# Input gates of an eight-layer model: weights held on four column groups, and a reordered input phase

### What is the reference?

```python
def _layernorm(x, axis=-1, eps=1e-05):
    m = jnp.mean(x, axis=axis, keepdims=True)
    v = jnp.var(x, axis=axis, keepdims=True)
    return (x - m) / jnp.sqrt(v + eps)
...
    def _L0_xattn_ref(q, k, v, igate_kernel, igate_bias, fgate_kernel, fgate_bias, rms_scale):
...
        gate_in = jnp.concatenate((q, k, v), axis=-1)
        ig = (gate_in @ igate_kernel + igate_bias).swapaxes(-1, -2)[..., None]
        fg = (gate_in @ fgate_kernel + fgate_bias).swapaxes(-1, -2)[..., None]
...
        h = jax.vmap(jax.vmap(_mlstm_head))(qh, kh, vh, ig, fg)
...
    x = x + _L0_xattn_ref(_layernorm(x, axis=-1), ctx_1024, ctx_1024, L0_xattn_igate_kernel, L0_xattn_igate_bias, L0_xattn_fgate_kernel, L0_xattn_fgate_bias, L0_xattn_rms_scale)
```

### What was edited?

The gate weights are padded from 8 to 32 columns and become the loaded weight, once for each of four groups of 32 columns of the array; for each group four sequences (512 columns) move at once, and the groups write four strips of 32 partitions of one bank. Sixteen sequences fill a bank. The gates come out with the gate on partitions, so each bank is copied to SBUF (bank 0 by ScalarE, bank 1 by VectorE) and turned back with four transposes; the bias sum reads the turned banks in four pieces. The products of the first sixteen sequences stand between the sixth and the seventh group of turned tiles. The sum of the two context weights moves from behind VectorE's first measure to behind the third measure and the second normalisation. GpSimd builds three masks before its roots, and the quad mask from 16 narrow columns and one broadcast product. In the next phase the semaphore counts and bank numbers follow (not shown).

```diff
@@ ... @@
+def columns_of_batches(T, R, bank, r, w, first=True, last=True, x=None):
+
+    x = R.XNT if x is None else x
+    for j in range(4):
+        b = 16 * r + 4 * j
+        mm = T.matmul(bank[32 * j:32 * j + 32, :], w[:, 0:32], x[:, b:b + 4, :].rearrange("p b t -> p (b t)"),
+                      start=first, stop=last)
+    return mm
+
+
+def of_tokens(bank, n):
+
+    return bank[:, :].rearrange("p (i j e) -> p j i e", i=4, j=4)[:, :, :, 0:n]
+
+
+def in_turn(ap):
+
+    return ap.rearrange("p (j i) e -> p j i e", j=4)
@@ -223,12 +243,13 @@
         m = Memory(nc, ctx, "in")
         stats, mean_var, var, rstd = (m.sb("stats", B, 6), m.sb("mean_var", B, 2), m.sb("var", B), m.sb("rstd", B))
         xn = m.sb("xn", 2, N, D)
-        gate_kv = m.sb("gate_kv", 8)
+        gate_kv, gatesT = m.sb("gate_kv", 32), m.sb("gatesT", 2, 512)
         x_in = [m.sem(f"x_in{c}") for c in range(PARTS)]
         ctx_in, made, gate_w = m.sem("ctx_in"), m.sem("made"), m.sem("gate_w")
         measured, gathered, var_ready, rstd_ready, xn_ready, turned, stored = (
             m.sem(n) for n in ("measured", "gathered", "var_ready", "rstd_ready", "xn_ready", "turned", "stored"))
-        gates_done = m.sem("gates_done")
+        gates_done, gates_turned = m.sem("gates_done"), m.sem("gates_turned")
+        gates_copied = [m.sem(f"gates_copied{r}") for r in range(2)]
         with nc.Block() as block:
             @block.sync
             def _(sp):
@@ -247,6 +268,19 @@
 
                 link(nc.gpsimd.affine_select(out=R.ident[:, :], in_=R.ones[:, :], compare_op=ALU.is_equal, fill=0.0,
                                              base=0, pattern=[[1, P]], channel_multiplier=-1))
+                link(nc.gpsimd.affine_select(out=R.upto[:, :], in_=R.ones[:, :], compare_op=ALU.is_ge, fill=0.0,
+                                             base=0, pattern=[[1, P]], channel_multiplier=-1))
+
+                link(nc.gpsimd.memset(R.future[:, :], 0.0))
+                link(nc.gpsimd.affine_select(out=R.future[:, :], in_=R.future[:, :], compare_op=ALU.is_ge, fill=1e30,
+                                             base=0, pattern=[[1, P]], channel_multiplier=-1))
+
+                link(nc.gpsimd.memset(R.head_of4[:, :, :], 1.0))
+                link(nc.gpsimd.affine_select(out=R.head_of4[:, :, :], in_=R.head_of4[:, :, :], compare_op=ALU.is_ge,
+                                             fill=0.0, base=0, pattern=[[-32, 4], [0, P]], channel_multiplier=1))
+                link(nc.gpsimd.affine_select(out=R.head_of4[:, :, :], in_=R.head_of4[:, :, :], compare_op=ALU.is_ge,
+                                             fill=0.0, base=31, pattern=[[32, 4], [0, P]], channel_multiplier=-1))
+
                 for c in range(PARTS):
                     part = slice(c * N, (c + 1) * N)
                     pool.wait_ge(var_ready, c + 1)
@@ -254,29 +288,16 @@
                         .then_inc(rstd_ready, 1)
 
 
-                link(nc.gpsimd.affine_select(out=R.upto[:, :], in_=R.ones[:, :], compare_op=ALU.is_ge, fill=0.0,
-                                             base=0, pattern=[[1, P]], channel_multiplier=-1))
-
-                link(nc.gpsimd.memset(R.future[:, :], 0.0))
-                link(nc.gpsimd.affine_select(out=R.future[:, :], in_=R.future[:, :], compare_op=ALU.is_ge, fill=1e30,
-                                             base=0, pattern=[[1, P]], channel_multiplier=-1))
-
-                link(nc.gpsimd.memset(R.head_of4[:, :, :], 1.0))
-                link(nc.gpsimd.affine_select(out=R.head_of4[:, :, :], in_=R.head_of4[:, :, :], compare_op=ALU.is_ge,
-                                             fill=0.0, base=0, pattern=[[-32, 4], [0, P]], channel_multiplier=1))
-                link(nc.gpsimd.affine_select(out=R.head_of4[:, :, :], in_=R.head_of4[:, :, :], compare_op=ALU.is_ge,
-                                             fill=0.0, base=31, pattern=[[32, 4], [0, P]], channel_multiplier=-1))
-
-                link(nc.gpsimd.memset(R.head_of_quad[:, :, :], 0.0))
-                for g in range(4):
-                    for j in range(4):
-
-                        link(nc.gpsimd.affine_select(out=R.pick[:, :], in_=R.ones[:, :], compare_op=ALU.is_ge, fill=0.0,
-                                                     base=-(32 * g + 8 * j), pattern=[[0, P]], channel_multiplier=1))
-                        link(nc.gpsimd.affine_select(out=R.pick[:, :], in_=R.pick[:, :], compare_op=ALU.is_ge, fill=0.0,
-                                                     base=32 * g + 8 * j + 7, pattern=[[0, P]], channel_multiplier=-1))
-                        link(nc.gpsimd.tensor_tensor(R.head_of_quad[:, j, :], R.head_of_quad[:, j, :], R.pick[:, :],
-                                                     ALU.add))
+                band, head = R.pick[:, 0:16], R.pick[:, 16:20]
+                link(nc.gpsimd.affine_select(out=band, in_=R.ones[:, 0:16], compare_op=ALU.is_ge, fill=0.0, base=0,
+                                             pattern=[[-8, 16]], channel_multiplier=1))
+                link(nc.gpsimd.affine_select(out=band, in_=band, compare_op=ALU.is_ge, fill=0.0, base=7,
+                                             pattern=[[8, 16]], channel_multiplier=-1))
+                link(nc.gpsimd.tensor_tensor(head, R.pick[:, 0:4], R.pick[:, 4:8], ALU.add))
+                for g in (2, 3):
+                    link(nc.gpsimd.tensor_tensor(head, head, R.pick[:, 4 * g:4 * g + 4], ALU.add))
+                link(nc.gpsimd.tensor_tensor(R.head_of_quad[:, :, :], bcast_mid(R.ones[:, :], 4), bcast_last(head, P),
+                                             ALU.mult))
 
             @block.vector
             def _(dve):
@@ -306,38 +327,49 @@
 
                 for c in range(PARTS):
                     measure(c)
-                    if c == 0:
-
+                    if c:
+                        normalise(c - 1)
+                    if c == 2:
                         R.arrived(dve, "gate_w")
                         V.tensor_tensor(gate_kv[:, :], R.gate_w[:, 1, :], R.gate_w[:, 2, :], ALU.add) \
                             .then_inc(gate_w, 1)
-                    else:
-                        normalise(c - 1)
                 normalise(PARTS - 1)
+                dve.wait_ge(gates_done, 2)
+                V.tensor_copy(gatesT[:, 1, :], R.bank[1][:, :]).then_inc(gates_copied[1], 1)
 
             @block.tensor
             def _(pe):
                 T = nc.tensor
                 pe.wait_ge(made, 2)
-                for c in range(PARTS):
-                    for half in range(2):
-                        k = 2 * c + half
-                        bank = R.bank[4 + k % 4]
-                        wait(pe, stored, k - 3)
-                        for i in range(4):
-                            b = 4 * k + i
-                            pe.wait_ge(xn_ready, b + 1)
-                            T.transpose(bank[:, i * P:(i + 1) * P], xn[:, c % 2, 4 * half + i, :], R.ident[:, :]) \
-                                .then_inc(turned, 1)
+
+                def turn_x(k):
+                    bank = R.bank[4 + k % 4]
+                    wait(pe, stored, k - 3)
+                    for i in range(4):
+                        pe.wait_ge(xn_ready, 4 * k + i + 1)
+                        T.transpose(bank[:, i * P:(i + 1) * P], xn[:, k // 2 % 2, 4 * (k % 2) + i, :], R.ident[:, :]) \
+                            .then_inc(turned, 1)
+
+                def gates(r):
+                    pe.wait_ge(stored, 4 * (r + 1))
+                    columns_of_batches(T, R, R.bank[r], r, R.gate_w[:, 0, :], last=False)
+                    columns_of_batches(T, R, R.bank[r], r, gate_kv, first=False, x=R.ctxT).then_inc(gates_done, 1)
+
+                for k in range(6):
+                    turn_x(k)
                 R.arrived(pe, "gate_w")
                 pe.wait_ge(gate_w, 1)
                 pe.wait_ge(ctx_in, 16)
-                pe.wait_ge(stored, B // 4)
-                for b in range(B):
-                    out = R.bank[0][:, b * 8:(b + 1) * 8]
-                    T.matmul(out, R.XNT[:, b, :], R.gate_w[:, 0, :], start=True, stop=False)
-                    mm = T.matmul(out, R.ctxT[:, b, :], gate_kv[:, :], start=False, stop=True)
-                mm.then_inc(gates_done, 1)
+                gates(0)
+                for k in range(6, B // 4):
+                    turn_x(k)
+                gates(1)
+                for r in range(2):
+                    pe.wait_ge(gates_copied[r], 1)
+                    for i in range(4):
+                        mm = T.transpose(R.bank[2 + r][:, i * P:(i + 1) * P], gatesT[:, r, i * P:(i + 1) * P],
+                                         R.ident[:, :])
+                mm.then_inc(gates_turned, 1)
 
             @block.scalar
             def _(act):
@@ -346,6 +378,9 @@
                     act.wait_ge(turned, 4 * (k + 1))
```

(60 more changed lines are left out.)

### What does the profiler show before the change?

One profiled execution on the slowest core, in us unless ns is written; L12 is line 12 of the kernel. 1 busy time (PEld: TensorE's weight loads), 2 busy tenths in 40 slices (PEclk: granted clock), 3 DMA queues, 4 the chain that ended last, 5 costly groups with the idle time before them and its releaser, 6 DMA issues. The chain is left out here.

```text
span 1958.6 us, 48656 instructions
## 1 busy us (share of the span) xinstructions
PE 1682.2 (86%) x14909; PEld 1344.1 (69%) x14909; DVE 1291.2 (66%) x3775; ACT 1074.4 (55%) x3606; POOL 932.7 (48%) x1084
## 2 busy tenths in 40 slices
PE   5688567999999998388489999899958999888999
PEld 4555345888888887388366666778845555567888
DVE  3388787566666664224568888577737989866555
ACT  1466213766767665055277777344437777753443
POOL 5488543333333332364366665233369888722220
PEclk9999999999999998599689999799978999988999
DMA  7133115997000001022100000000000000000000
GB/s 265 58 91 92 33 51 77 129 128 75 0 0 0 0 0 44 27 73 77 40 10 9 9 8 8 1 1 1 1 14 18 15 16 15 11 5 1 13 13 20
DMA packets 132438, 70.96 MB, mean 36 GB/s; under 512 B 46192, under 2 KB 122880, under 8 KB 131936
## 3 DMA queue, kind: packets, MB, share of 16 engines
q1 hardware_dynamic: 129824, 64.32, 16.4%
q0 software_dynamic: 2496, 5.13, 0.8%
HBM read 43.24 MB, written 26.18 MB: 35 GB/s over the span
## 5 line engine op out<-in xcount | busy, mean ns | idle before, releaser
L1284 ACT ACTIVATE a_prob<-bank,a_neg_max 128x128 f32<-128x128 f32 x1024 | 281.9, 423 | 35.6 <-DVE a_neg_max L1063 35.1
L908 ACT ACTIVATE a_prob<-bank,a_neg_max 128x128 f32<-128x128 f32 x512 | 180.7, 379 | 126.3 <-DVE a_neg_max L829 126.3
L1063 DVE TENSOR_REDUCE a_neg_max<-bank 128x4 f32<-128x512 f32 x256 | 164.2, 684 | 75.6 <-PE bank L1188 75.6
L1198 PE MATMUL bank<-ident,a_prob 128*128 128x128 f32 x1024 | 164.7, 285 | 35.0 <-DVE a_probT L1070 26.1
L885 POOL TENSOR_TENSOR a_prob<-a_prob,a_rden 128x512 f32<-128x512 f32 x128 | 130.6, 1040 | 124.0 <-DVE a_rden L867 123.9
L1032 POOL TENSOR_TENSOR a_qk_rstd<-a_qk_var,minus_half 128x32 f32<-128x32 f32 x32 | 173.7, 5429 | 27.7 <-DVE a_normed L1101 26.6
L1198 PEld LDWEIGHTS bank<-ident,a_prob 128*128 128x128 f32 x1024 | 114.6, 143 | 72.8 <-ACT a_prob L1284 35.0
L172 POOL TENSOR_TENSOR a_ln_rstd<-a_ln_var,minus_half 128x1 f32<-128x1 f32 x96 | 53.2, 554 | 219.4 <-DVE a_ln_var L167 219.4
L829 DVE TENSOR_REDUCE a_neg_max<-bank 128x4 f32<-128x512 f32 x128 | 82.5, 687 | 102.3 <-PE bank L744 99.1
L1996 DVE TENSOR_TENSOR mlp_wact<-mlp_act,mlp_choice 128x512 f32<-128x512 f32 x128 | 88.7, 693 | 92.9 <-PE bank L1805 92.5
L1839 ACT ACTIVATE mlp_sil<-bank 128x512 f32<-128x512 f32 x128 | 76.6, 599 | 122.9 <-DVE mlp_act L1989 86.3
(11 more groups left out here) (380 smaller groups left out, 4626.3 us busy)
## 6 DMA issues: line engine op xcount, KB each, us to landing
expert_rows<-a_zeros SPq DMA_DIRECT2D x16, 1088.0 KB, 15.8
m_mb<-running_max_rows SPq DMA_DIRECT2D x32, 256.0 KB, 3.3
f_w<-in_experts SPq DMA_DIRECT2D x64, 64.0 KB, 1.8
a_cv<-in_ctxT SPq DMA_DIRECT2D x64, 64.0 KB, 1.8
mlp_x_slot<-expert_rows SPq DMA_DIRECT2D x46, 64.5 KB, 2.1
mlp_w<-in_f_w1b SPq DMA_DIRECT2D x8, 258.0 KB, 4.2
X<-in_x SPq DMA_DIRECT2D x4, 512.0 KB, 4.9
ctxT<-in_ctxT SPq DMA_DIRECT2D x1, 2048.0 KB, 10.5
```

The lines of the kernel that those rows point to most:

```text
L908: ins = nc.scalar.activation(prob[:, h, odd, i * P:(i + 1) * P], R.bank[2 + odd][:, i * P:(i + 1) * P], ACT.Exp, bias=neg_max[:, odd, i:i ...
L1063: V.tensor_reduce(neg_max[:, q, :], sc, AX.X, ALU.max, negate=True).then_inc(s["maxed"], 1)
L1198: mm = T.transpose(R.bank[TURN_BANK][:, i * P:(i + 1) * P], prob[:, d, q, i * P:(i + 1) * P], R.ident[:, :])
L1284: ins = nc.scalar.activation(prob[:, d, q, i * P:(i + 1) * P], R.bank[2 + q][:, i * P:(i + 1) * P], ACT.Exp, bias=neg_max[:, q, i:i + 1])
```

### What were the times without the change?

| what | value |
|---|---|
| median time of 3 runs | 1961.87 us (1957.24 to 1965.38) |
| profiled execution, its time | 1960.35 us |
| profiled execution, its span | 1958.6 us |
| mean granted TensorE clock | 0.947 of full |
| PE busy | 1682.2 us (86%) |
| DVE busy | 1291.2 us (66%) |
| ACT busy | 1074.4 us (55%) |
| POOL busy | 932.7 us (48%) |

### What did the forecast say?

Two costs in series were taken to set the input stage: VectorE's 7.83 us wait and its 29.47 us wait for 64 narrow products. Bias sum at about 37 instead of 61.3 us: 1,962 - 24 = 1,938 us, range 1,931 to 1,947.

### Faster or slower?

The kernel now needs 1.6% less time.

The changed kernel took 1930.78 us (median of 4 runs, 1928.3 to 1933.18) beside 1963.51 us for the kernel before (4 runs, 1957.24 to 1965.38): ratio 0.9839, 95% interval 0.9812 to 0.9866. The profiled execution took 1928.3 us.

A forecast was written before the change was run, and what follows sets the result against it.

The forecast's parts named there:

- VectorE's wait, in series ahead of the products: Input phase: VectorE stands 7.83 us for the gate weights; moving the sum ends normalising near 24 us instead of 31.82.
- masks built ahead of the roots: GpSimd, idle until 7 us: building large masks first costs nothing and frees the last 16 normalisations, 267 ns instead of 346.
- The four column groups overlap: TensorE's gate products: four groups should overlap; if not, products take 29 us and the time is about 1,958 us.
- The price of four products: TensorE's wide gate products: four taken as 2.2 us, each half 4.4 us; one such f32 product takes 1.84 us.
- The mask off the path: GpSimd in the input phase: the shortened mask work ends by 25 us, off the path.
- 3 us from the end of the second half to the bias sum: Input phase's end: second half ends near 34 us; copy, eight transposes and change of block put bias sum at about 37.

### Why was the prediction right, and which term it had too large?

The main cause of the gain: TensorE no longer spends 27.4 us on 64 narrow gate products at the end of the input phase. Sixteen wide ones on four column groups take 2.84 + 1.85 us, the first half of them ahead of the last turned tiles. The bias sum, which opens the next phase, starts at 32.95 us instead of 61.29. With the narrow products put back in the changed kernel, it started at 53.97 us and the kernel took 1950.22 us instead of 1930.78.

- **VectorE's wait, in series ahead of the products: right.** The prediction took away the 7.83 us for which VectorE stood waiting for the gate weights and put the end of normalising near 24 us; 1.09 us of the wait stayed, and the end was 24.82 us (31.82 before). The prediction also held that masks built ahead of the roots would leave the last 16 normalisations free, at 267 ns each; they took 5.16 us, 323 ns each (346 before). One of them took 1.20 us beside GpSimd's new broadcast product, in every kernel here that has this product. It cost nothing here: TensorE was busy with the first half of the wide products until 25.11 us. With the sum put back behind the first measure VectorE stood for 9.06 us, the bias sum started 7.41 us later and the kernel took 1939.16 us.
- **The four column groups overlap: right.** The prediction rested this on other products of this kernel, 40 ns a record on 32-column groups against 133 on the whole array. Eight more products of the same shape, all on one group, cost 6.87 us, 0.86 each; on four groups, four cost 0.88 us together. So a product is not cheap because it has 32 columns; it is cheap because three others run beside it. By these figures (an estimate) all sixteen on one group would have taken 16 x 0.86 = 13.8 us at the faster pace, and at the slower pace of 1.71 us each 27.4 us, no less than the 64 narrow ones: turning the product around would by itself have won half of that time at best. The Trainium skill, page "TensorEngine Tiling (Array Packing)", section "Theoretical Speedup", promises up to a factor of four for a dimension of at most 32, and these traces agree: four took 0.88 us, and one after the other they take 4 x 0.86 = 3.44, a factor of 3.9.
- **The price of four products: the term that was mis-sized.** The prediction took one product's 1.84 us from the first attention layer and set 2.2 us for four, a fifth more, so 4.4 us a half. Nothing was to be added: the first four cost 1.71 us, less than that one product. And the price belonged to the lower of TensorE's two clock levels, 1.2 GHz: the layer that it was read from shows a granted clock of 0.50 in the changed kernel, with the same 1137 ns a record. In the second half the same work took 0.88 us, about half as long, which is the other level, 2.4 GHz. The granted clock reads 1.00 in both halves, so there the level is read from the durations: 1062 ns a record in the first four, 592 to 618 in the second half. From 20.16 us on TensorE had run turned tiles and the first four wide products with no idle time in the timeline when the pace rose, within the next four (1.13 us). The halves took 2.84 and 1.85 us. Of the 4 us by which the bias sum came earlier than predicted (32.95 against 37), these two account for nearly all: 8.8 - 4.7 = 4.1 us.
- **The mask off the path: right, but only because it was shortened too.** The prediction had the new mask end by 25 us; it ended at 23.97. With the old mask in the changed kernel GpSimd worked until 41.37 us, the bias sum started at 42.30 and the kernel took 1941.37 us. Before the change the old mask ended at 51.94 us and held nothing up, since the narrow products ended at 60.58.
- **What the prediction left out: SyncE.** It allowed 3 us from the end of the second half to the bias sum; 3.67 us were measured (29.28 to 32.95). The input block ends when every engine has arrived. TensorE was done at 30.83 us, SyncE issued weight loads until 32.10. Before the change those loads were issued until 30.94 us, far ahead of the products' end, so they held nothing up. With ten of them moved to the next block the bias sum followed TensorE's last turn by 0.74 us instead of 2.12, but the loads then delayed the next phase's first reading back from 42.3 to 43.5 us, so nothing was won.
- **The whole: 24 us predicted, 28.3 in the stage, about 33 in the medians.** The predicted 1,938 us were 7 too many: 1930.78 us stands at the very edge of the range of 1,931 to 1,947, 0.22 us below its low figure. About 4 us of the gain lie in 1,640 us of code that is the same in all kernels and whose length differed by 8.4 us between eight profiles; that part of the distance to the prediction may be chance. The interval of the ratio, 0.9812 to 0.9866, is 26 to 37 us and holds the 28.3. Whether the earlier start itself shortens a later stage by a few us is left open; nothing here shows it.

The three parts do not add. Taken back one at a time the products cost 21.0 us at the bias sum, the old mask 9.35 and VectorE's wait 7.41, 37.8 together, while all of them gave 28.34. The products and the wait alone make 28.4: they stand in series. The mask runs beside them, and the old one, hidden behind the narrow products before, shows only once they are gone.

### What carries over to other kernels?

A product of a small matrix, here 128 x 8, with much data is worth turning around: load the small matrix once for each of four column groups and let four pieces of data move at once; price four as one, at the clock level that the durations around it show. When the longest of several engines in a block is shortened, list the end of every other one first, the queue that issues transfers among them: here GpSimd, with its old mask, would have ended the block at 41 us, and SyncE did at 32. Judge a change of a short stage by where the next stage starts in the trace, since unchanged stages behind it scattered by more than some of the effects.

### What did the runs show of the hardware?

- A product that waits for its column group does not hold up those behind it, up to a point. With x and context products alternating strip by strip, all four groups started together, and the half took 1.88 us as it did in the other order. With eight more products on the first group ahead of the second half, from 26.44 us, the other three groups started only at 32.48 us, beside the last but one of their 16 records. The Trainium skill, page "TensorE: Matmul & The Clock Gate", section "Architectural detail: the array is 16× 32×32, not 1× 128×128", says that TensorE can pull weight loads ahead of matmuls in flight; the records here show matmuls of other groups passing as well. How far ahead a product can pass was not measured.
- TensorE's clock rose, to judge by the durations, while wide products ran on all four groups: four took 1.71 us at first, the next four 1.13, and four took 0.88 us in the second half. The 64 narrow products, put back in place of them, went on for 27.4 us at one pace, 0.43 us each from the first to the last.
- A normalising operation of VectorE that took 0.33 to 0.37 us otherwise took 1.20 us in the changed kernel when it stood beside GpSimd's 1.04 us product over 512 columns, with the sum put back behind the first measure as well, and likewise in the four other kernels with this product.
- The granted clock of the page can be empty of meaning in the first part of a run: it showed full clock for the first attention layer before the change and half after it, with 1137 ns a record in both. The same page of the Trainium skill, section "Seeing it yourself", warns that recorded clock events are not to be trusted one by one; here the durations contradict the row in the first part of the run.
